# The 3x3 tiles' chain in three planned pieces, and the residual sum behind the last transposes

### Which function is being tuned?

```python
t = cbs(gn(x), cv1_w, cv1_bn, 0)                 # cbs: convolution, batch norm, SiLU
ys = [t[:, :C], t[:, C:]]                        # C = 256
for i in range(2):
    yi = ys[-1]
    z = cbs(yi, m_cv1_w[i], m_cv1_bn[i], 1)      # 3x3
    q, k, v = conv2d(z, m_qkv_w[i], 0)           # 4 heads of 64
    a = softmax(einsum(q, k + r) * 64 ** -0.5)
    z = silu(bn(conv2d(einsum(a, v), m_cv2_w[i], 0)))
    ys.append(yi + z)
x = x + cbs(concatenate(ys), cv2_w, cv2_bn, 0)
x = x + layer1(gn(x))                            # a 1x1 convolution, 512 to 512
```

### What does the change do?

The list of steps changes; on the engines the chain of a 3x3 tile is cut in three steps, `conv_end` (last matmuls, sums of the planes; for b = 1 tanh and linear part too), `m1_silu` and `m1_split`. For b = 0 the two tiles of the first image half end first and their pieces alternate; the other half's follow with projections, maxima and steps of the group norm between. V tiles 0 and 1 go between the last tile's pieces. The second query projection of the second half moves from step 1 to step 4. The last shift row is planned two steps earlier. In the tail of b = 1 the first `cv2` tile's step on VectorE comes after the last transpose, and the load it needs waits for the transpose of its own slot.

```diff
@@ -437,9 +437,12 @@
             use, w = plan_tile("cv2", i, m, n)
             for half in range(2):
                 plan("cv2_half", i, m, n, use, half)
-                if half:
-                    plan("cv2", i, m, n, use, w, again_ring.take(("dve_x1", ("cv2", i, m, n))))
+                if not half:
+                    yield
+            if n == 0 and m == 0:
                 yield
+            plan("cv2", i, m, n, use, w, again_ring.take(("dve_x1", ("cv2", i, m, n))))
+            yield
 
         def cv2(i, m, n):
             for _ in plan_cv2(i, m, n):
@@ -449,10 +452,8 @@
         STEPS = len(GROUPS_OF) * JT
         MAX_AHEAD = 2
         LAST_MAX = STEPS - JT - MAX_AHEAD
-        NORM_PARTS = {(1, 0, 0): 1, (1, 0, 1): 2, (1, 1, 0): 1}
-        HALF_1 = (((("k", 1, 0), 0), (("v", 0), 2), (("v", 1), 2), (("k", 0, 1), 0), (("v", 2), 2), (("v", 3), 2), (("k", 1, 1), 0)),
-                  ((("v", 0), 1), (("v", 1), 0), (("k", 0, 1), 0), (("v", 2), 2), (("v", 3), 2), (("k", 1, 1), 0)))
-        AMONG = {0: ("q", 0, 1), 1: ("q", 1, 1)}
+        HALF_1 = (("k", 0, 1), 0), (("v", 2), 2), (("v", 3), 2), (("k", 1, 1), 0)
+        AMONG = {0: ("q", 0, 1), 4: ("q", 1, 1)}
         ON_POOL = ("q", 0, 1), ("q", 1, 1), ("v", 0), ("v", 1), ("v", 2), ("v", 3)
 
         def way(s):
@@ -501,42 +502,73 @@
                     w, freed_by = wide_ring.take(("pool_lo", key)), ("act_cast", key)
                 plan(*(() if kind == "v" else ("project",)), *key, banks.take(1.3 if kind == "v" else 2.6, 1.6, freed_by), w)
 
+            m1_use = {}
+
             def conv_end(m, n):
+
                 banks.ends(conv_use[b, m, n], 2.6 if b == 0 else 3.9, 2.2, b == 0)
-                plan("conv_end", i, b, m, n, conv_use.pop((b, m, n)), wide_ring.take(("dve_lo", ("m1", i, b, m, n))))
-                for _ in range(NORM_PARTS.get((b, n, m), 0)):
-                    next(ahead, None)
+                m1_use[m, n] = conv_use.pop((b, m, n)), wide_ring.take(("dve_lo", ("m1", i, b, m, n)))
+                plan("conv_end", i, b, m, n, *m1_use[m, n])
+
+            def m1_silu(m, n):
+                plan("m1_silu", i, b, m, n, *m1_use[m, n])
+
+            def m1_split(m, n):
+                plan("m1_split", i, b, m, n, *m1_use[m, n])
 
             if b == 0:
                 for m in range(HT):
                     plan_conv(i, b, m, 0, 2, 0)
-                for row in range(3):
-                    plan_conv(i, b, 0, 1, row, 0)
+                    conv_end(m, 0)
                 next(ahead, None)
-                conv_end(0, 0)
-                conv_end(1, 0)
-                for row in range(2):
-                    plan_conv(i, b, 0, 1, row, 1)
+                for m in range(HT):
+                    m1_silu(m, 0)
+                for m in range(HT):
+                    m1_split(m, 0)
+                plan_conv(i, b, 0, 1, 0, 0)
+                plan_conv(i, b, 0, 1, 0, 1)
+                next(ahead, None)
+                for row, k in ((1, 0), (1, 1), (2, 0)):
+                    plan_conv(i, b, 0, 1, row, k)
                 conv_end(0, 1)
-                for row in range(3):
-                    plan_conv(i, b, 1, 1, row, 0)
+                piece("q", 0, 0)
+                m1_silu(0, 1)
+                piece("k", 0, 0)
+                m1_split(0, 1)
                 next(ahead, None)
-                piece("q", 0, 0)
-                piece("k", 0, 0)
-                for row in range(2):
-                    plan_conv(i, b, 1, 1, row, 1)
-                    next(maxima)
+                for k in range(HT):
+                    plan_conv(i, b, 1, 1, 0, k)
+                next(maxima)
+                plan_conv(i, b, 1, 1, 1, 0)
+                next(maxima)
                 piece("q", 1, 0)
+                plan_conv(i, b, 1, 1, 1, 1)
+                next(maxima)
+                piece("k", 1, 0)
+                plan_conv(i, b, 1, 1, 2, 0)
                 next(maxima)
                 conv_end(1, 1)
+                next(ahead, None)
+                next(maxima)
+                piece("v", 0)
+                m1_silu(1, 1)
+                next(maxima)
+                piece("v", 1)
+                m1_split(1, 1)
+                next(maxima)
                 next(maxima)
             else:
                 for m in range(HT):
                     plan_conv(i, b, m, 0, 2, 0)
                     conv_end(m, 0)
+                    m1_silu(m, 0)
+                    m1_split(m, 0)
+                    next(ahead, None)
                 conv_begin(i, b, 0, 1)
                 plan_conv(i, b, 0, 1, 2, 0)
                 conv_end(0, 1)
+                m1_silu(0, 1)
+                m1_split(0, 1)
                 piece("q", 0, 0)
                 piece("k", 0, 0)
                 for quarter, _ in enumerate(plan_conv_begin(i, b, 1, 1)):
@@ -549,9 +581,14 @@
                 next(maxima)
                 conv_end(1, 1)
                 next(maxima)
+                piece("v", 0)
+                m1_silu(1, 1)
+                m1_split(1, 1)
+                next(maxima)
+                piece("v", 1)
             if (i, b) != (B - 1, NB - 1):
                 plan("c3_load", i, b)
-            for at, count in HALF_1[b]:
+            for at, count in HALF_1:
                 piece(*at)
                 for _ in range(count):
                     next(maxima)
@@ -584,7 +621,7 @@
                 freed_by, hold = (("act_exp", (i, b, s)), 1.4) if w else (("dve_lo", ("p", i, b, s)), 4.2)
                 use = banks.take(0.9, hold, freed_by, pair=True)
                 plan("logits", i, b, s, use, w)
-                if s % JT == JT - MAX_AHEAD and s // JT + 1 < len(GROUPS_OF):
+                if s % JT == JT - (MAX_AHEAD if s < STEPS - 2 * JT else 4) and s // JT + 1 < len(GROUPS_OF):
                     plan_shift_row(i, b, s // JT + 1)
                 if late:
                     plan("p_lo", *late)
@@ -601,7 +638,7 @@
                 fill = chain(*(plan_conv_begin(i, b + 1, m, 0) for m in range(HT)))
             else:
                 fill = chain(*(plan_cv2(i, m, 0) for m in range(CT)))
-            turns = (2, 1, 1, 0) if b + 1 < NB else (1, 1, 1, 0)
+            turns = (2, 1, 1, 0) if b + 1 < NB else (1, 1, 2, 0)
 
             def fill_in(count):
                 for _ in range(count):
@@ -1073,9 +1110,13 @@
                         e.wait_ge(*u_full.at("m1", i, b, m, n))
                         until_free(e, w)
                         e.activation(wide[:, w.slot, 0:HALF // 2], plane(use, 2), ACT.Copy, scale=0.5).then_inc(*act_copy.up("m1_mid", i, b, m, n))
-                        silu_halves_of(w, ("m1", i, b, m, n), "m1", b * HT + m)
                     else:
                         silu_halves(("m1", i, b, m, n), use, w, "m1", b * HT + m)
+                elif kind == "m1_silu" and a[1] == 0:
+                    i, b, m, n, use, w = a
+                    silu_halves_of(w, ("m1", i, b, m, n), "m1", b * HT + m)
+                elif kind == "m1_split":
+                    i, b, m, n, use, w = a
                     e.wait_ge(*dve_u.at("m1", i, b, m, n))
                     e.activation(z[:, m, 0, HH[n]], wide[:, w.slot, HALF:HW], ACT.Copy).then_inc(*act_cast.up("m1", i, b, m, n))
                 elif kind == "sums":
@@ -1336,7 +1377,6 @@
                     ins.then_inc(*dve_lo.up("wino", i, b, k, n))
                 elif kind == "conv_end":
                     i, b, m, n, use, w = a
-                    tile = ("m1", i, b, m, n)
                     if b == 0:
                         add, less = wide[:, w.slot, 0:HALF // 2], wide[:, w.slot, HALF // 2:HALF]
                         e.wait_ge(*act_copy.at("m1_mid", i, b, m, n))
@@ -1345,7 +1385,12 @@
                         e.wait_ge(*dve_u.now())
                         e.tensor_tensor(wide[:, w.slot, HALF:HW].rearrange("p (n j) -> p j n", j=2), wide[:, w.slot, 0:HALF].rearrange("p (j n) -> p j n", j=2),
                                         ps_u[:, use.slot, :].rearrange("p (j n) -> p j n", j=2), ALU.add).then_inc(*dve_u.up("m1_pairs", i, b, m, n))
-                    silu_product(tile, w)
+                elif kind == "m1_silu":
+                    i, b, m, n, use, w = a
+                    silu_product(("m1", i, b, m, n), w)
+                elif kind == "m1_split":
+                    i, b, m, n, use, w = a
+                    tile = ("m1", i, b, m, n)
                     e.wait_ge(*act_cast.at(*tile))
                     e.tensor_tensor(z[:, m, 1, HH[n]], wide[:, w.slot, HALF:HW], z[:, m, 0, HH[n]], ALU.subtract).then_inc(*dve_lo.up(*tile))
                 elif kind == "project":
@@ -1585,7 +1630,7 @@
                     e.dma_start(taps_of((b + 1) % NB).rearrange("p a b c -> p (a b c)"), w_c3_dram[(b + 1) % NB]).then_inc(*got_c3.up(i, b))
                 elif kind == "cv2":
                     i, m, n, use, w, x_use = a
-                    e.wait_ge(*a_full.at("o", i, NB - 1, HT - 1, 1))
```

(1 more changed line is left out.)

### Where does the old version spend its time?

One profiled execution on the slowest core, in us unless ns is written; L12 is line 12 of the kernel. 1 busy time (PEld: TensorE's weight loads), 2 busy tenths in 40 slices (PEclk: granted clock), 3 DMA queues, 4 the chain that ended last, 5 costly groups with the idle time before them and its releaser, 6 DMA issues.

```text
span 3302.1 us, 62928 instructions
## 1 busy us (share of the span) xinstructions
PE 2951.3 (89%) x27780; PEld 1628.3 (49%) x27780; DVE 1950.7 (59%) x2679; ACT 1719.1 (52%) x2148; POOL 1126.3 (34%) x807
## 2 busy tenths in 40 slices
PE   3658999989998999989999899989999899999997
PEld 3525544544545545555445445455455454455453
DVE  5646565665657645665656656576565646566463
ACT  1224655374743737355553738337463656538372
POOL 1213541152511544135411525114431445015151
PEclk8879999999999999999999999999999999999998
DMA  4200010100002010100101000020001001010001
GB/s 140 90 26 30 2 39 27 52 30 25 16 26 80 2 39 11 67 30 2 39 27 52 30 39 2 26 80 2 39 14 64 30 1 40 27 55 2 1 8 45
DMA packets 35905, 112.01 MB, mean 34 GB/s; under 512 B 12976, under 2 KB 15024, under 8 KB 32944
## 3 DMA queue, kind: packets, MB, share of 16 engines
q1 hardware_dynamic: 35632, 107.98, 9.0%
HBM read 85.69 MB, written 22.28 MB: 33 GB/s over the span
## 4 chain that ended last, share of the span: by engine, by line
PE 67%; DVE 14%; ACT 10%; issue 4%; POOL 3%; DMA 1%; SPq 0%; POOLq 0%; DVEq 0%; ACTq 0%
PE ps_u L781 36%; PE ps_u L948 11%; PE ps_u L795 5%; DVE row_max L1375 4%; PE ps_o L969 4%; PE ps_u L922 3%; PE ps_o L970 3%; PE ps_o L971 3%; ACT ps_u L1131 2%; ACT wide L1131 2%; DVE wide L1152 1%; DVE probs L1385 1%; POOL y_rest L1495 1%; DVE o_nat L1395 1%; PE ps_u L817 1%
## 5 line engine op out<-in xcount | busy, mean ns | idle before, releaser
L1375 DVE TENSOR_REDUCE row_max<-ps_u 128x2 f32<-128x1024 f32 x512 | 616.6, 1221 | 228.6 <-PE ps_u L922 228.4
L1517 POOL TENSOR_TENSOR probs<-wide,probs 128x1024 f16<-128x1024 f32 x256 | 544.9, 2131 | 167.8 <-ACT probs L1135 157.2
L948 PE MATMUL ps_u<-qk 64*128 64x512 f16 x3072 | 422.5, 381 | 72.3 <-DVE probs L1385 35.2
L969 PEld LDWEIGHTS ps_o<-v_ext,probs 128*128 128x128 f16 x4096 | 374.9, 96 | 170.3 <-issue 139.3
L1152 DVE SCALAR_TENSOR_TENSOR wide<-wide 128x512 f32<-128x512 f32 x256 | 180.9, 709 | 433.7 <-ACT wide L1015 376.5
L969 PE MATMUL ps_o<-v_ext,probs 128*128 128x65 f16 x4096 | 431.7, 193 | 0.9
L970 PE MATMUL ps_o<-v_ext,probs 128*128 128x64 f16 x4096 | 429.1, 195 | 0.0
L971 PE MATMUL ps_o<-v_ext,probs 128*128 128x65 f16 x4096 | 426.4, 191 | 0.0
L781 PE MATMUL ps_u<-y_pad,w_c 128*128 128x512 f16 x1728 | 394.1, 383 | 0.0
L970 PEld LDWEIGHTS ps_o<-v_ext,probs 128*128 128x128 f16 x4096 | 380.5, 97 | 4.3
L971 PEld LDWEIGHTS ps_o<-v_ext,probs 128*128 128x128 f16 x4096 | 381.5, 99 | 0.0
(11 more groups left out here) (215 smaller groups left out, 4606.2 us busy)
## 6 DMA issues: line engine op xcount, KB each, us to landing
w_c<-w_c_dram SPq DMA_DIRECT2D x7, 3072.0 KB, 10.1
w_c<-w_c_dram SPq DMA_DIRECT2D x8, 2304.0 KB, 9.2
xn<-in_x_dram SPq DMA_DIRECT2D x32, 512.0 KB, 5.7
o_nat<-in_x_dram SPq DMA_DIRECT2D x64, 256.0 KB, 2.8
out_dram<-qk SPq DMA_DIRECT2D x32, 512.0 KB, 2.6
w_c_dram<-w_c SPq DMA_DIRECT2D x1, 3072.0 KB, 9.8
qk<-in_L_conv_m_cv_w_dram SPq DMA_DIRECT2D x2, 1152.0 KB, 7.1
probs<-in_L_conv_m_cv_w_dram SPq DMA_DIRECT2D x2, 1152.0 KB, 11.4
```

Source lines behind the costliest of these rows:

```text
L948: ins = e.matmul(ps_u[:, use.slot + q, :], lhsT, rhs, start=k == 0, stop=k == 3)
L969: e.matmul(o, p_part(s, 0)[:, cols], v_ext[:, jt, h, 0:HD + 1], start=first, stop=False)
L1375: e.reduce_max(row_max[:, g % 2, :, it, half], ps_u[:, use.slot:use.slot + 2, :], axis=AX.X).then_inc(*dve_max.up(i, b, g, half, it))
L1517: e.tensor_tensor(p_part(s, 1), wide[:, w.slot, :], p_part(s, 0), ALU.subtract).then_inc(*pool_lo.up("p", i, b, s))
```

### How long did it take before?

| what | value |
|---|---|
| time, median of 3 runs | 3306.73 us (3301.99 to 3308.95) |
| profiled execution, its own time | 3303.84 us |
| profiled execution, span | 3302.1 us |
| mean granted clock | 0.971 |
| PE busy | 2951.3 us (89%) |
| DVE busy | 1950.7 us (59%) |
| ACT busy | 1719.1 us (52%) |
| POOL busy | 1126.3 us (34%) |
| PE's share of the chain that ended last | 67% |
| DVE's and ACT's shares of it | 14% and 10% |

### What did the forecast say?

TensorE, 89% busy, bounds the kernel, so its idle time can be won: 2.3 + 4.5 + 1.3 + 0.5 = 8.6 us per image, 69 us in eight. Predicted 3238 us, range 3205 to 3280.

### Faster or slower?

Run time went down by 3.0%.

The changed kernel takes 3204.84 us (median of 4 runs, 3202.08 to 3206.20) against 3304.36 us before: a ratio of 0.9697, 95% interval 0.968 to 0.9713, or 99.5 us less.

The account below looks back on a forecast made before the run.

Parts of the forecast that it names:

- fewer waits should also spare some dips of the granted clock, which I leave out: Whole kernel: fewer TensorE waits should also avoid some drops of its granted clock; no size was counted in the sum.
- tail: End of attention in the second block: nearly all of TensorE's 21.2 us in eight waits goes, 2.3 us per image.
- first 3x3 stage: First block: interleaved chains in three pieces, with maxima in the gaps, cut TensorE's 9.84 us idle by 4 to 5 us per image.
- second 3x3 stage: Second block: a maximum ahead of the product shortens TensorE's 2.73 us wait by about 1.3 us per image.
- both attentions: Query projection moved from step 1 to 4: may free 0.5 to 1 us per block, counted 0.5 us per image.
- about 3 us of waiting stay, in the last tile: First block's 3x3 stage: last tile's chain still gates the second half's projections, so about 3 us of waiting stay.
- The 3.42 us wait is one for row maxima, which queue behind the chain: First block's 3x3 stage: row maxima queue behind whole chains on VectorE, once for 3.42 us of TensorE time.
- In-order engines could undo the gain, giving 3325 us: Steps between pieces wait for TensorE, delaying tiles: 1.5 us more waiting in each of 16 blocks, 3325 us; slower 0.03.

### Why was the prediction too small?

**The main cause: TensorE waits less, as forecast.** The kernel became 99.5 us faster (3304.36 to 3204.84 us) because TensorE, which bounds it, waits less in three places of each image: the first and second 3x3 stage and the tail. TensorE's idle time fell by 75.2 us, where 69 were forecast. The largest part is the cut of the 3x3 tiles' chain: with the pieces joined again and all else kept (the group norm's variance step moved out of the way) the kernel took 3262.05 us, 57 us more than with them cut. The tail part alone took it from 3303.01 to 3272.85 us, 30 us. The 12 us left over were not traced to a single part of the change.

**The step that failed: "fewer waits should also spare some dips of the granted clock, which I leave out".** It was not a small term: TensorE's busy time, for the same matmuls, fell by 24.0 us over the whole kernel. The sum put this at nothing without a reason, and the forecast of waiting alone (69 us) came out 6 us too small. Behind the long waits TensorE ran for some microseconds at 0.50 of full speed, 1.2 GHz instead of 2.4: in the tail 12 matmuls took 4.35 us that take 2.75. In an image cut at the same places in both traces, the busy time of the same matmuls fell by 1.84 us in the tail, 1.40 us in the first stage and 1.50 us in the second, together 4.7 us. Eight times that is more than 24.0 us, because the fall in the second stage came in only five of eight images and because other stretches, attention among them, grew. The strongest evidence is a kernel in which every needed matmul waits for what it waited for and which only fills the three longest per image with matmuls whose results nobody reads: it took 3272.69 us against 3302.20, so in the kernel before the clock behind those waits cost about 29.5 us on its own. The row that priced it stood in the profile before: the granted clock reads 0.94 over 27 us of the first stage, and the missing 0.06 of 27 us is 1.6 us per image (an estimate from that row).

**The sum, term by term, in one image.** Forecast 8.6 us, measured 382.28 - 368.81 = 13.5 us:

| term | forecast | waiting | clock (busy time) | measured |
|---|---|---|---|---|
| tail | 2.3 | 2.73 | 1.84 | 4.57 |
| first 3x3 stage | 4.5 | 5.00 | 1.40 | 6.40 |
| second 3x3 stage | 1.3 | 1.56 | 1.50 | 3.06 |
| both attentions | 0.5 | 0.10 | -0.66 | -0.56 |

In this image's attention the granted clock reads 1.00 before and after, so the busy time that grew there is not the clock's.

- *Tail: TensorE waits because VectorE does the residual sum first, and with the sum behind the last transposes nearly all of the wait goes.* Right that it goes: the wait row of 21.2 us is gone. Incomplete in the reason: of the 2.65 us, VectorE itself stood idle 1.25 us for the load of the sum's operand. The waiting was sized 0.4 us too small, and the clock was left out.
- *First stage: about 3 us of waiting stay, in the last tile.* Right: 3.64 us stay. The 5.00 us that went are five shorter waits ahead of the last tile (1.74, 1.35, 0.84, 0.65 and 0.64 us), which the forecast did not name. I had not seen that what stays is three waits of 1.39, 1.07 and 1.18 us with matmuls between, and that the clock then holds at 1.00. That it holds is in part luck: with one query projection planned three steps earlier, the same three waits were followed by a clock of 0.57, at 1.7 us per image.
- *The 3.42 us wait is one for row maxima, which queue behind the chain.* Right as to what ended it. For about the first 2.1 us ScalarE's copy of the key tile was missing as well (matmuls put in right behind that copy's wait started after 2.14 us of idling); it too stood behind the chain, and the change moves it ahead.
- *Second stage: a maximum ahead of the product shortens the wait.* Right: from 2.73 us to 1.27 us.
- *Moving the query projection from step 1 to step 4 frees 0.5 us.* Wrong in sign: with the projection back at step 1 attention took 70.64 us per block and not 71.45 (71.17 before the change). The total did not move by it (3202.37 us against 3204.84), since that kernel's first stage lost 1.7 us per image to a lower clock.
- *In-order engines could undo the gain, giving 3325 us.* This did not happen to the change, but it is real: with the pieces joined and the norm's step left in its new place, TensorE waited 6.29 us ahead of a tiny product of the group norm and the kernel took 3310.68 us against 3303.01 before. (The price given for it, 1.5 us in each of 16 blocks, makes 3331 us when put on 3306.73, and not 3325.)

The Trainium skill, "Perfetto Trace Analysis", section "Optimization Strategy", says that where the most-contended engine changes over time, interleaving those regimes may improve performance. The runs agree on a small scale, inside one stage: with VectorE's row maxima and TensorE's V tiles put into the gaps of a chain that passes between ScalarE and VectorE, the two 3x3 stages took 60 us less in eight images than with each tile's chain in one piece.

### What carries over to other kernels?

Price a wait of the bounding TensorE by what stands behind it too: take the granted clock of the few microseconds after the wait, and count the extra length of those matmuls. A chain that alternates between two engines should be planned in pieces with independent work between, since engines that take their steps in order otherwise leave each gap empty (1.73 us of VectorE's time per gap here). A wait that can't be removed is better broken by matmuls that were needed anyway, though that did not keep the clock up in every kernel here. Before moving a step out of the way, look whether it waits for something itself: 1.25 us of the tail's wait was a load. When steps are moved in one shared list, look at every small step near them: one group-norm product in the wrong place made TensorE wait 6.29 us in an image here, and the kernel with it took 3310.68 us against 3262.05 with that step alone moved (both with whole chains).

### What did the runs show of the hardware?

- The same wait does not always bring the clock down. In the kernel before, the stretch with the second stage took 80.3 to 80.5 us in five images and 78.76 us in three, with an idle time of 3.8 to 3.9 us in both: 1.7 us is what one fall costs there. Behind a wait of 2.14 us, the same 14 extra matmuls took 4.87 us in one image and 3.18 us in another.
- It also falls behind short waits at times. With the query projection at step 1, the first stage has the waits of 1.39, 1.07 and 1.18 us at the same places as the changed kernel, and the clock of the next 4 us is 0.57, where the changed kernel reads 1.00. What decides between them was not tried; a part of this change's gain hangs on it, 1.7 us in each of seven images.
- In the tail before, the granted clock fell behind the wait and not in it: with the wait's end at 1693.90 us, it reads 1.00 in the wait and in the 0.9 us behind it, and 0.50 from 1696.00 us. In the wait of 5.20 us that the joined pieces leave (1795.8 to 1801.0 us), it fell inside the wait. The Trainium skill, "TensorE: Matmul & The Clock Gate", section "What's actually happening", says that recent activity decides the clock, which agrees. The row behind the tail's wait, then two rows of the longer wait:

```profile
1693.90:1694.80 0.90, 0.90 (x5) 0.42 (x6) 0.00 (x0) 0.00 (x0) 0.00 (x0) 1.00 0.62 228
...
1795.80:1799.50 3.70, 0.01 (x1) 0.00 (x0) 1.28 (x3) 2.66 (x5) 0.00 (x0) 1.00 0.93 384
1799.60:1801.00 1.40, 0.00 (x0) 0.00 (x0) 1.35 (x2) 0.47 (x1) 0.86 (x1) 0.50 1.00 421
```
